# A perceiver layer with top-2 experts on one core: cross-attention with moved low parts, folds and normalisation, and the first two slot groups of the experts filled by products with matrices of ones and zeros

### Which function is being tuned?

```python
def reference(x, ctx_1024, ...):            # x: 4 x 256 x 256, ctx: 4 x 4096 x 256, float32
    # cross-attention: 8 heads of 64
    q = split_heads(xn @ Wq1)
    k = concat([split_heads(xn @ Wk1), split_heads(ctx @ Wk2)], axis=1)
    v = concat([split_heads(xn @ Wv1), split_heads(ctx @ Wv2)], axis=1)
    sim = einsum('bihd,bjhd->bhij', q, k) * 64 ** -0.5
    out = einsum('bhij,bjhd->bihd', softmax(sim), v)
    x = x + (out.reshape(B, N1, 512) @ Wo + bo)
    x = x + mixer(layernorm(x))             # attention for 64 tokens of a batch, a state-space scan for the others
    # experts: 1024 tokens, 8 experts, hidden 512, the 2 best of each token
    xf = layernorm(x).reshape(1024, 256)
    top_w, top_i = top_k(softmax(xf @ router_w.T), 2)
    combine = zeros.at[tokens, top_i].add(top_w / sum(top_w))
    g = einsum('nd,ehd->neh', xf, w_gate)
    u = einsum('nd,ehd->neh', xf, w_up)
    y = einsum('neh,edh->ned', silu(g) * u, w_down)
    return x + einsum('ned,ne->nd', y, combine)
```

### Which lines change?

In the cross-attention:

- In the fill phase the loads of all context chunks are issued ahead of those of the other batches' tokens and the bias, and the normalisation of those tokens moves from group 1 to group 4. The low part of the first values' weights is made on VectorE and no longer on GpSimd. The keys of groups 0 and 1 are projected before the values of group 0.
- In the odd units VectorE splits a step's keys behind the step's shifts and no longer ahead of them, so that the maximum that the value projection waits for is reduced earlier. In the even units the last tile of values is projected in step 1, ahead of the weighing, and no longer in step 0.
- The sum of the probabilities: GpSimd folds the two halves of the sum before the last tile's probabilities are there, and then adds the two halves of that tile; the weights' split that stood ahead moves behind. TensorE's column sums wait for this.
- The normalisation of the heads, except that of the last unit, moves from VectorE to GpSimd.

In the experts' stage the first two groups no longer come from DRAM. GpSimd makes low parts of all tokens. From each token's slot number VectorE makes a matrix of ones and zeros (tokens x 256 slots), and TensorE multiplies the tokens' high and low parts with it, 32 products of 128x256 for a group, which leaves the group transposed and split in PSUM. The loads of the slots wait until both are done; the scatter stays.

```diff
@@ -301,7 +301,7 @@
             if u % 2 == 0 and u > 0:
-                return [(u // 2, HG - 1)] if d == 0 else []
+                return [(u // 2, HG - 1)] if d == 1 else []
             return []
...
@@ -348,10 +348,10 @@
             load_chunk(0, 1)
+            for c in range(2, CHUNKS):
+                load_chunk(0, c)
             sp.dma_start(X1[:, QT:TT, :], x[1:B, :, :].rearrange("b (t p) d -> p (b t) d", p=P)).then_inc(rest_loaded, 16)
             sp.dma_start(bo_sb, bo.rearrange("(a d) -> a d", a=1).broadcast_to([P, D])).then_inc(rest_loaded, 16)
-            for c in range(2, CHUNKS):
-                load_chunk(0, c)
             sp.dma_start(wo_sb[:, :, :], wo.rearrange("(c p) n -> p c n", p=P)).then_inc(rest_loaded, 16)
...
@@ -413,15 +413,30 @@
+            def normalize(u):
+                b, p = u // PAIRS, u % PAIRS
+                pool.wait_ge(sums_inverted, u + 1)
+                if u == 0:
+                    pool.wait_ge(bias_added, TT)
+                if b > 0 and p == 0:
+                    pool.wait_ge(out_projected, b)
+                pool.tensor_tensor(heads_T[:, p, :], raw[:, 0, :], raw[:, 1, :], ALU.mult).then_inc(o_normalized, 1)
...
             def fold_sums(u):
+                n = (u + 1) * HG - 1
                 both = prob_sum[:, :].rearrange("p (h t q) -> p h t q", h=2, t=2)
-                pool.wait_ge(summed, sums_done((u + 1) * HG - 1))
+                new = probs[:, n % RING, :].rearrange("p (h t q) -> p h t q", h=2, t=2)
+                pool.wait_ge(summed, sums_done(n) - 1)
                 pool.tensor_tensor(both[:, :, 0, :], both[:, :, 0, :], both[:, :, 1, :], ALU.add).then_inc(folded, 1)
+                pool.wait_ge(exp_done, n + 1)
+                pool.wait_ge(folded, 2 * u + 1)
+                pool.tensor_tensor(both[:, :, 0, :], both[:, :, 0, :], new[:, :, 0, :], ALU.add).then_inc(folded, 1)
+                pool.wait_ge(folded, 2 * u + 2)
+                pool.tensor_tensor(both[:, :, 0, :], both[:, :, 0, :], new[:, :, 1, :], ALU.add).then_inc(summed, 1)
...
             split_weights(0)
-            split_values_weights(0)
             for c in range(CHUNKS):
...
@@ -435,17 +450,20 @@
                     add_probs(u, 2 * d - 1)
+                if d == STEPS - 1 and u < U - 1:
+                    fold_sums(u)
+                elif d >= 1 and not (u == U - 1 and late(2 * d)):
+                    add_probs(u, 2 * d)
                 if d == STEPS - 1 and u + 2 < U:
                     split_weights(u + 2)
-                if d >= 1 and not (u == U - 1 and late(2 * d)):
-                    add_probs(u, 2 * d)
-                if d == STEPS - 1 and u < U - 1:
-                    fold_sums(u)
+                if u > 0 and d == (1 if u % 2 == 0 or u == U - 1 else 2):
+                    normalize(u - 1)
                 if d == 3 and u % 2 == 0 and u + 2 < U:
                     split_values_weights(u // 2 + 1)
-                c = chunk_due(u, d)
-                if c is not None:
-                    split_chunk(u // PAIRS + 1, c)
...
+                for e in {STEPS - 2: (), STEPS - 1: (d - 1, d)}.get(d, (d,)):
+                    if chunk_due(u, e) is not None:
+                        split_chunk(u // PAIRS + 1, chunk_due(u, e))
                 if d == 6 and u + 2 < U:
...
@@ -525,12 +543,16 @@
             for g in range(NG):
-                store_k_hi(0, g)
-                if g + AHEAD < CHUNKS:
+                if g != 1:
+                    store_k_hi(0, g)
+                if g > 0 and g + AHEAD < CHUNKS:
                     split_chunk(0, g + AHEAD)
...
                     store_values(0, j)
-                if g == 1:
+                if g == 0:
+                    store_k_hi(0, 1)
+                    split_chunk(0, AHEAD)
+                if g == 4:
                     norm_rest.root(act, 0)
...
@@ -570,6 +592,8 @@
                         store_k_hi(v, d + 1)
+                    for c, j in v_due(u, d):
+                        store_values(c, j)
                     exponentials(u, 2 * d + 1)
...
@@ -594,6 +618,13 @@
+            def split_values_weights():
...
+                dve.wait_ge(wv_hi_done, 1)
+                dve.tensor_tensor(wv_lo[:, :, :, :].rearrange("p k c n -> p (k c n)"), wv_raw,
+                                  wv_hi[:, :, :, :].rearrange("p k c n -> p (k c n)").bitcast(F32),
+                                  ALU.subtract).then_inc(wv_split, 1)
...
             def split_q(v):
...
@@ -648,14 +679,10 @@
-            def normalize(u):
-                b, p = u // PAIRS, u % PAIRS
-                dve.wait_ge(sums_inverted, u + 1)
-                if u == 0:
-                    dve.wait_ge(bias_added, TT)
-                if b > 0 and p == 0:
-                    dve.wait_ge(out_projected, b)
-                dve.tensor_tensor(heads_T[:, p, :], O[:, 0:N1] if u == U - 1 else raw[:, 0, :], raw[:, 1, :],
+            def normalize_last():
+                dve.wait_ge(sums_inverted, U)
+                dve.wait_ge(o_normalized, U - 1)
+                dve.tensor_tensor(heads_T[:, PAIRS - 1, :], O[:, 0:N1], raw[:, 1, :],
                                   ALU.mult).then_inc(o_normalized, 1)
...
@@ -677,17 +704,18 @@
             split_own(0)
+            split_values_weights()
             split_q(0)
...
                 split_keys(0, g)
-                if g == 1:
+                if g == 4:
                     dve.wait_ge(rest_loaded, 48)
...
                         reduce_max(0, g - 1, qt)
-                if 2 <= g < 5:
-                    for t in (2 * g - 4, 2 * g - 3):
+                if 5 <= g < 8:
+                    for t in (2 * g - 10, 2 * g - 9):
                         norm_rest.apply(dve, 0, X1[:, QT:TT, :], xl_next, t)
...
@@ -709,13 +737,14 @@
                         invert_sums(u - 1)
-                        normalize(u - 1)
                     continue
...
                     reduce_max(v, d - 1, 1)
-                    if u % 2 == 1 or d == 1:
+                    if u % 2 == 0 and d == 1:
                         split_keys(v, d)
                 shift(u, 2 * d)
+                if following and u % 2 == 1 and d == STEPS - 1:
+                    split_keys(v, d)
                 if following:
...
@@ -724,10 +753,8 @@
                         invert_sums(u - 1)
-                    if u % 2 == 1 and d == (2 if following else 1):
-                        normalize(u - 1)
-                    if following and u % 2 == 0:
-                        split_keys(v, d + 1)
+                    if following:
+                        split_keys(v, d + 1 if u % 2 == 0 else d)
                 elif following:
...
@@ -895,7 +922,7 @@
                     if part is prob_sum:
-                        pe.wait_ge(summed if u == U - 1 else folded, sums_done(U * HG - 1) if u == U - 1 else u + 1)
+                        pe.wait_ge(summed, sums_done((u + 1) * HG - 1))
                     last = 1 if u == U - 1 else 0
...
@@ -931,8 +958,11 @@
             project_queries(0)
+            project_keys(0, 0, 0, 0)
             for g in range(NG - 1):
-                project_keys(0, g, 0, 0)
...
+                if g != 1:
+                    project_keys(0, max(1, g), 0, 0)
                 for j in group_tiles(g):
...
@@ -975,12 +1005,15 @@
                         project_keys(v, d + 1, maxima, values)
+                        for c, j in v_due(u, d):
+                            project_values(c, j, maxima)
+                            values += 1
                     for j in weighed:
                         weigh(u, j)
-                    for c, j in v_due(u, d):
-                        project_values(c, j, maxima)
-                        values += 1
                     if u % 2 == 1:
+                        for c, j in v_due(u, d):
+                            project_values(c, j, maxima)
+                            values += 1
                         project_keys(v, d + 1, maxima, values)
...
@@ -2339,11 +2372,24 @@
         with nc.sbuf_tensor("ex_xf_T", [P, DC, B * N1], F32) as xf_T:
+            with nc.sbuf_tensor("ex_in_slot", [P, TT, BIG], F32R) as in_slot:
+                pass
...
+        with nc.sbuf_tensor("ex_xr_hi", [P, TT, D], F32R) as xr_hi:
             pass
-        h_hi = [sb(f"h_hi{i}", [P, HC2, BIG], F32R) for i in range(2)]
-        h_lo = [sb(f"h_lo{i}", [P, HC2, BIG], F32R) for i in range(2)]
-        xt = [sb(f"xt{i}", [P, 2, ROW]) for i in range(XT)]
+        h_hi, h_lo = zip(*((sb(f"h_hi{i}", [P, HC2, BIG], F32R), sb(f"h_lo{i}", [P, HC2, BIG], F32R))
+                           for i in range(2)))
+        slot_iota = sb("slot_iota", [P, BIG])
+        offset = sb("offset", [P, K_TOP, TT])
+        outside = sb("outside", [P, K_TOP, TT])
+        offset_in = sb("offset_in", [P, TT])
+        xt = [sb(f"xt{i}", [P, 2, ROW]) for i in range(2)]
+        with nc.sbuf_tensor("ex_xr_lo", [P, TT, D], F32R) as xr_lo:
+            pass
```

(67 more changed lines are left out.)

### What did one profiled run look like?

How to read it: one execution, slowest core, us unless ns; L and a number is a source line. 1 busy time by engine, 2 the same in 40 slices (tenths; PEclk the granted TensorE clock), 3 DMA queues, 4 the chain that set the end, 5 groups by cost and what they waited for, 6 DMA issues and landing times. The chain is left out here.

```text
span 1634.6 us, 27801 instructions
## 1 busy us (share of the span) xinstructions
PE 1428.3 (87%) x10912; PEld 1066.5 (65%) x10912; DVE 1153.8 (71%) x1305; ACT 731.3 (45%) x986; POOL 1059.5 (65%) x550
## 2 busy tenths in 40 slices
PE   4999999999999999999989999997697777827995
PEld 4767776776776676677667667764444444517995
DVE  2697587568659757856965885787676999644663
ACT  3454445544435543444554444443345333224773
POOL 4386569757547974854986674676134999443885
PEclk8999999999999999999999999999798999958998
DMA  5000021000003000000300000000214700092333
GB/s 177 14 10 11 1 88 50 1 14 16 7 14 100 24 2 14 20 1 27 100 11 1 24 11 1 1 2 4 82 37 190 199 1 0 8 371 56 61 60 58
DMA packets 62382, 76.37 MB, mean 47 GB/s; under 512 B 6385, under 2 KB 47985, under 8 KB 61857
## 3 DMA queue, kind: packets, MB, share of 16 engines
q1 hardware_dynamic: 57168, 68.51, 13.4%
q0 software_dynamic: 5088, 6.11, 2.5%
HBM read 58.39 MB, written 17.25 MB: 46 GB/s over the span
## 5 line engine op out<-in xcount | busy, mean ns | idle before, releaser
L413 POOL TENSOR_TENSOR xa_prob_sum<-xa_prob_sum,xa_probs 128x1024 f32<-128x1024 f32 x234 | 564.4, 2412 | 198.4 <-ACT xa_probs L516 183.0
L613 DVE TENSOR_REDUCE xa_maxes<-psum 128x2 f32<-128x1024 f32 (+1 forms) x288 | 333.3, 1161 | 231.3 <-PE psum L842 229.8
L516 ACT ACTIVATE xa_probs<-xa_probs 128x1024 f32<-128x1024 f32 x272 | 287.8, 1059 | 421.0 <-DVE xa_probs L638 420.7
L638 DVE TENSOR_TENSOR xa_probs<-psum,xa_max_rows 128x1024 f32<-128x1024 f32 x272 | 329.8, 1215 | 2.8 <-POOL xa_prob_sum L413 1.0
L885 PE MATMUL psum<-xa_probs,xa_vals 128*64 128x256 f32 x2176 | 270.1, 387 | 1.3 <-ACT xa_probs L516 1.2
L885 PEld LDWEIGHTS psum<-xa_probs,xa_vals 128*64 128x64 f32 x2176 | 142.0, 136 | 98.0 <-issue 34.1
L767 PE MATMUL psum<-xa_wv_hi,xa_ctx_hi 128*128 128x256 f32 x512 | 149.6, 292 | 28.4 <-DVE xa_maxes L613 28.4
L869 PE MATMUL psum<-xa_q_hi,xa_k_hi 64*128 64x256 f32 x1088 | 157.2, 284 | 1.0 <-DVE xa_probs L638 0.9
L871 PE MATMUL psum<-xa_q_lo,xa_k_hi 64*128 64x256 f32 x1088 | 154.4, 279 | 0.0
L873 PE MATMUL psum<-xa_q_hi,xa_k_lo 64*128 64x256 f32 x1088 | 154.3, 279 | 0.0
L842 PE MATMUL psum<-xa_k_hi,xa_q_hi 64*128 64x512 f32 (+1 forms) x604 | 136.6, 455 | 12.5 <-DVE xa_maxes L613 8.5
(11 more groups left out here) (337 smaller groups left out, 2939.5 us busy)
## 6 DMA issues: line engine op xcount, KB each, us to landing
xa_ctx_in<-in_ctxT_dram SPq DMA_DIRECT2D x32, 512.0 KB, 3.7
ex_slots<-mx_blank_tile SPq DMA_DIRECT2D x2, 4372.5 KB, 36.4
xa_stage<-in_L_xattn_Wk_dram SPq DMA_DIRECT2D x32, 128.0 KB, 2.5
xa_stage<-in_L_xattn_Wv_dram SPq DMA_DIRECT2D x16, 256.0 KB, 3.0
ex_raw<-in_L_ffn_w_gate_dram SPq DMA_DIRECT2D x8, 512.0 KB, 10.5
ex_raw<-in_L_ffn_w_up_dram SPq DMA_DIRECT2D x8, 512.0 KB, 10.8
ex_raw<-in_L_ffn_w_down_dram SPq DMA_DIRECT2D x8, 512.0 KB, 11.1
ex_xt<-ex_slots SPq DMA_DIRECT2D x15, 265.0 KB, 2.7
```

The costliest lines, as they stand in the source:

```text
L413: pool.tensor_tensor(prob_sum[:, :], prob_sum[:, :], probs[:, n % RING, :], ALU.add).then_inc(summed, 1)
L516: nc.scalar.activation(probs[:, n % RING, :], probs[:, n % RING, :], ACT.Exp, scale=HD ** -0.5).then_inc(exp_done, 1)
L613: dve.tensor_reduce(maxes[:, qt, :, g:g + 1], max_banks(v, g, qt)[:, :, 0:group_keys(g)[1]], AX_X, ALU.max).then_inc(max_reduced, 1)
L638: dve.tensor_tensor(probs[:, n % RING, :].rearrange("p (h t q) -> p h t q", h=2, t=2), S[:, 2 * (n % 2):2 * (n % 2) + 2, :].rearrange("p h ...
```

### How long did it take before?

| | |
|---|---|
| time before, median of 3 | 1638.0 us (1632.49 to 1638.19) |
| profiled execution, its own time | 1636.36 us |
| its span in the profile | 1634.6 us |
| busy in the span | PE 87%, DVE 71%, POOL 65%, ACT 45% |
| fill phase, 20 to 40 us | PE busy 11.49 of 20 us, granted clock 0.74 |
| units, 200 to 1000 us | PE busy 756.6 of 800 us, granted clock 1.00 |
| routing, 1440 to 1480 us | PE busy 3.5 of 40 us, granted clock 0.50 to 0.52 |
| groups of the experts, 1500 to the end | PE busy 117.9 us, granted clock 0.95 |

### What was expected?

TensorE was taken to set the pace wherever the change acts, busy for 95% of the units. Terms 22 + 11 + 8 + 11 = 52 us off 1638, less a few for returning waits, gave 1590 us, between 1572 and 1612.

### What happened to the run time?

The kernel now needs 3.0% less time.

| | before | after |
|---|---|---|
| time, median of 4 runs | 1636.6 us (1632.49 to 1638.19) | 1587.07 us (1584.25 to 1591.09) |
| ratio | | 0.9703, 95% interval 0.9674 to 0.9732 |
| span of the profiled execution | 1634.6 us | 1582.5 us |
| fill phase, until the first unit's maxima are stored | 78.0 us | 63.7 us |
| units, until the mixer's first statistics | 1064.3 us | 1031.7 us |

A forecast was written before the change was run, and what follows sets the result against it.

The forecast's parts named there:

- Units, forecast 33 us: Cross-attention units: TensorE's waits for VectorE's maximum and GpSimd's fold shrink, 22 us and 11 us.
- 22 us for the maxima: Units: of TensorE's 32.2 us in 52 waits for VectorE's maximum, 22 us go; some may become other waits.
- 11 us for the fold: Units: of TensorE's 13.2 us in 14 waits for GpSimd's fold, 11 us go; two half adds are left.
- Fill phase, forecast 8 us: Fill phase: 8 us of 12.5 us of TensorE stalls from early normalisation and GpSimd's low part go.
- the reserve of 4.5 us: Fill phase: only 8 of 12.5 us counted, since the normalisation's VectorE chain in group 4 can stall TensorE again.
- the stalls of 8.5 and 4.0 us: Fill phase: TensorE stalls laid to the early normalisation awaiting its load and to the low part on GpSimd.
- Experts, forecast 11 us: Experts' stage: first product near 1461 instead of 1480.4 us, limited by group 2's load and 32 more products a group; 11 us.
- the stall for group 2: Experts' stage: group 2's load through DRAM cannot be issued before 1475 us, so TensorE stalls again; no size given.
- The sum, forecast 1590 us: Whole kernel: 52 us off 1638, less a few for waits that come back: 1590 us.
- The forecast's strongest rival: Units: longer GpSimd work delays the probabilities' ring about 4 us in each of 16 units, giving 1650 us; no chance given.

### Why the sum was right, and two of its terms were not

The main cause of the gain is an order on VectorE. In the odd units TensorE's projection of values waited for a reduced maximum, and VectorE split a step's keys, 0.63 us, ahead of that reduction. With the split behind the shifts (the subtraction of the maxima from the scores) the waits fell from 32.2 us in 52 to 5.7 us in 7. Putting this order back alone took the kernel from 1587.07 to 1614.78 us: 27.7 us, where the whole change gave 49.5. The parts are not independent. This order, the fold on GpSimd, the early normalisation and the old experts' stage, each put back alone, cost 27.7, 11.6, 15 to 18 and 2.9 us, together 57 to 60.

- **Units, forecast 33 us: right, in mechanism and size.** The forecast was 22 us for the maxima and 11 us for the fold (GpSimd adding the two halves of the probabilities' sum). The waits fell by 26.5 and 13.2 us, and new waits of 7.5 us came, 4.9 of them for low parts of context chunks on GpSimd; the stage became 32.6 us shorter. Putting the fold alone back gave 1598.66 us, 11.6 us more. The two put back singly cost 39.3 us together, more than the stage gained. The traces show what lies between: the new waits, and 37.1 us of waits for maxima, not 32.2, when the keys' split alone was put back.
- **Fill phase, forecast 8 us: right in mechanism, too small.** It gave 14.3 us. The step that failed was the reserve of 4.5 us for the normalisation of the other batches' tokens, which in group 4 was to stall TensorE again. It did not: the waits for a maximum in the fill phase are 1.2 us. And one term was missing, slower products behind the stalls of 8.5 and 4.0 us that the change removed. Behind each of them products of 128x256 took 0.41 us for more than 4 us, and 0.28 us later. Behind the longer one the granted clock was 0.67 from 34 to 40 us; behind the shorter one the profile's row gives 1.00 all the same. TensorE's busy time in the phase fell from 55.2 to 51.6 us with the same work, and its waits from 22.8 to 12.4 us. Putting the normalisation and its loads back early brought the first unit's start from 63.7 to 78.2 us, so the moved projections and the low part on VectorE give nothing by themselves. One reading was not exact: the early normalisation was said to wait for its load, but the wait counts three loads. The last to land, at 28.5 us in the kernel before, was that of the output weights, which the normalisation does not read; its tokens, issued at 10.4 us, took 7.0 us to land. Whether a wait for the tokens alone would have done as well as the move was not run.
- **Experts, forecast 11 us: right in mechanism, too large.** They gave 3.8 us by the profile; with the old experts' stage behind the changed cross-attention the kernel took 1589.95 us, 2.9 us more. The first product came 9.4 us behind the table of slots, as forecast. The forecast also saw that group 2, the first that still comes through DRAM, would set the gain. From the scatter's first issue to group 2's transposes the time fell from 43.2 to 31.1 us, 12.1 us; the stall for group 2 that it expected was 1.1 us here and up to 5.8 us in three other traces with these experts. The step that failed is that the routing ahead of this was taken to stay as it was: the scatter itself starts 7.0 us later in the stage (27.9 us instead of 20.9). Of this 3.8 us is VectorE's add of 128x512, which took 4.53 us instead of 0.69 beside GpSimd's new subtraction; with that subtraction moved to VectorE the add took 0.69 us. Another 3.1 us is the router's 32 products, 6.97 us instead of 3.85, at a granted clock of 0.50. Behind group 2 another 1.4 us went, and not on TensorE: its last product came 0.7 us sooner behind group 2's transposes, but the kernel's end then took another 17.5 us instead of 15.4, as GpSimd's adds to the sums in DRAM finished later. In all four traces with the matrices and the subtraction on GpSimd this end took 17.4 to 18.0 us, in the other three 15.1 to 15.4; why is not shown. 12.10 less 6.95 less 1.35 leaves the 3.8.
- **The sum, forecast 1590 us, measured 1587.07.** That it is so close is luck: the fill phase gave 6 us more than was counted and the experts 7 us less. Only the units' part was right for its own reasons.
- **The forecast's strongest rival, GpSimd too slow for the ring of buffers with probabilities,** did not come: in the units VectorE's shifts waited 0.3 us for GpSimd's sums, where it was 1.0. From 200 to 1000 us GpSimd is busy for 72% of the time, where it was 69%, and the only trace of it on TensorE is the 4.9 us of waits for chunks.

What stays open is why the router's products ran at half clock in some executions. TensorE's instructions of the stage up to there are the same in all seven traces. The 32 products took 3.9 us in both traces with the old experts' stage, and with the changed one 4.8 us in two traces and 7.0 us in three. So the change in the experts may have a part in it, but is not enough to explain it. Nor is it shown that the 3.1 us would be saved: in the trace with the early normalisation put back the products took 4.8 us and the scatter started 25.5 us into the stage, yet the stage took 204.3 us, more than the 202.8 of the changed kernel.

### What carries over to other kernels?

When a wait is short and comes very often, look at what the releasing engine does just ahead of the release; if that has its own consumer only later, swap the two. Here the mean wait (0.62 us) beside the length of the operation ahead (0.63 us) said that nearly all of it could go, and 26.5 of 32.2 us went. When the first parts of a pipeline get a short cut, ask where the first part without it is tied: here the gain was what lay between, and the work put ahead of that tie on any engine was taken off it. When an engine waits for a load, see which loads the wait counts. Ask of a stall that goes also what clock the products behind it ran at: in this fill phase that was 3.6 us on top of 10.4 us of waits.

### What did the runs show of the hardware?

A subtraction on GpSimd and an add on VectorE, both with two inputs in SBUF, hardly ran side by side. In the changed kernel the add started 0.2 us behind the subtraction and ended 0.55 us behind its end:

```profile
1398.81 4.18 POOL L2513 TENSOR_TENSOR ex_xr_lo<-ex_xr,ex_xr_hi 128x2048 fp32r<-128x2048 f32 x1 [16.66 <-ACT ex_xr_hi L2559]
1399.01 4.53 DVE L2664 TENSOR_TENSOR ex_above<-ex_above,ex_same 128x512 f32<-128x512 f32 x1
```

In all four traces with the subtraction there the add takes 4.53 us, in the three without it 0.69. The Trainium skill's page "SBUF — State Buffer" says in "Who interferes with whom" that a VectorE instruction with two SBUF inputs contends with a GpSimd instruction that reads SBUF; this trace agrees, with 4.53 us against 0.69. The same section says that the order of issue decides which of the two blocks; the trace agrees, as the add, which came second, lost 3.84 us to a subtraction of 4.18 us.

Another pair of operations on the two engines showed the like in the fill phase. Two operations of the normalisation, each with one tensor in SBUF as its input, together took 4.68 us beside GpSimd's low parts of chunks, and 0.72 us when GpSimd stood idle:

```profile
44.33 4.80 POOL L380 TENSOR_TENSOR xa_ctx_lo<-xa_ctx_in,xa_ctx_hi 128x1024 fp32r<-128x1024 f32 x2
44.60 4.68 DVE L136 TENSOR_SCALAR xa_xl<-X,xa_norm_rest_agg,xa_norm_rest_rstd 128x256 f32<-128x256 f32 x2
...
52.07 0.72 DVE L136 TENSOR_SCALAR xa_xl<-X,xa_norm_rest_agg,xa_norm_rest_rstd 128x256 f32<-128x256 f32 x2
```

It cost little there: TensorE waited 1.2 us for maxima in the whole phase. The other way round, long issues of the scatter on GpSimd, whose median is 0.96 us, stood beside subtractions on VectorE. With the tokens' low part moved to VectorE one took 3.05 us that began 0.08 us behind a subtraction of 2.29 us, and in the kernel before two took 2.38 and 1.90 us beside two such subtractions. That the subtractions caused it was not tested by a run of its own.
